# Filler products on TensorE around the norms, and the low part of the expert weights cut in two pieces

## The edit

Norms: four filler products (128x128) after the first two averages of a centred norm, nine ahead of the first powers of one that is not centred (g1o, g2o); 13 bf16 fillers of 512 columns while the constants load, ahead of f1n; 14 fillers in `add_to`, ahead of g2n. Routers of g1 and g2: of the 41 fillers between the steps of DVE the 35 earlier ones go, and 6 stay. Experts with `halves=2` (f1e, f2e): POOL cuts the low part of the next expert's 512 columns in two pieces of 256, at step 0 and step 2, and that of the down weights at step 4 in place of 2. All four expert stages: the low part of the very last step is cut by DVE instead of POOL.

```diff
     with Phase(nc, "load") as p:
         loaded = p.sem("loaded")
         zeroed = p.sem("zeroed")
+        idle = p.ps("idle")
         block = p.block()
+        @block.tensor
+        def _(pe):
+            pe.wait_ge(zeroed, 1)
+            for _ in range(13):
+                pe.matmul(idle[:], sbuf["zero_bf"][:, 0:128], sbuf["zero_bf"][:], start=True, stop=True)
         @block.sync
         def _(sp):
...
         @block.tensor
         def _(pe):
+            def keep_busy(products):
+                for _ in range(products):
+                    pe.matmul(spread[NCH - 1][:, 0:128], sbuf["mean_w"][:], sbuf["ident"][:],
+                              start=True, stop=True)
             def average(n):
                 if n >= 2:
                     pe.wait_ge(centered, n - 1)
...
             if center:
                 average(0)
                 average(1)
+                keep_busy(4)
+            else:
+                keep_busy(9)
             powers(0)
             if center:
                 average(2)
...
     def __init__(self, phase, weights, halves):
-        self.weights = weights
+        self.weights, self.pieces = weights, halves
         self.width, self.down_width = halves * 256, halves * 128
         self.h_high, self.h_low = phase.sb("h_high", [128, T], F32R), phase.sb("h_low", [128, T], F32R)
         self.w = [phase.sb(f"w{s}", [128, self.width]) for s in range(2)]
...
     def load(self, sp, k, slot):
-        sp.wait_ge(self.w_low_done, k + 1)
+        sp.wait_ge(self.w_low_done, self.pieces * (k + 1))
         sp.dma_start(self.w[slot][:], self.weights[bass.ds(k, 1), :, 0:self.width].rearrange(
             "e p c -> (e p) c")).then_inc(self.w_loaded[slot], 16)
         sp.wait_ge(self.down_low_done, k + 1)
...
         act.activation(self.down_high[0][:], self.w_down[0][:], ACT.Copy).then_inc(self.down_high_done, 1)
     def low_of_first(self, pool):
-        pool.sem_inc(self.w_low_done, 2)
+        pool.sem_inc(self.w_low_done, 2 * self.pieces)
         pool.sem_inc(self.down_low_done, 2)
-        self.cut_weights(pool, 0, 0)
+        for piece in range(self.pieces):
+            self.cut_weights(pool, 0, 0, piece)
         self.cut_down(pool, 0, 0)
-        pool.wait_ge(self.w_low_done, 3)
+        pool.wait_ge(self.w_low_done, 3 * self.pieces)
         pool.wait_ge(self.down_low_done, 3)
-    def cut_weights(self, pool, k, slot):
+    def cut_weights(self, pool, k, slot, piece):
+        at = chunk(piece, 256)
         pool.wait_ge(self.w_high_done, k + 1)
-        pool.tensor_tensor(self.w_low[slot][:], self.w[slot][:], self.w_high[slot][:], ALU.subtract
-                           ).then_inc(self.w_low_done, 1)
+        pool.tensor_tensor(self.w_low[slot][:, at], self.w[slot][:, at], self.w_high[slot][:, at],
+                           ALU.subtract).then_inc(self.w_low_done, 1)
     def cut_down(self, pool, k, slot):
         pool.wait_ge(self.down_high_done, k + 1)
...
                     pe.matmul(idle[:], sbuf["mean_w"][:], sbuf["ident"][:], start=True, stop=True)
             for steps_done, products in ([(1, 8), (5, 6), (21, 11), (37, 3), (40, 3)] if softmax_first else
-                                         [(1, 8), (17, 11), (33, 3), (34, 5), (35, 3), (36, 3), (37, 3),
-                                          (40, 3)]):
+                                         [(37, 3), (40, 3)]):
                 pe.wait_ge(vec, steps_done)
                 keep_busy(products)
             pe.wait_ge(combine_done, 1)
...
     pairs = routed // 2
     LEAD, SLOTS = 3, 4
     BY_POOL = 2
-    CUT_AT, CUT_DOWN_AT = 0, 2
+    CUT_AT, CUT_DOWN_AT = 0, 2 * halves
     with Phase(nc, tag) as p:
         y = [p.ps(f"y{n}") for n in range(NCH)]
         gate_up = [p.ps(f"gate_up{s}", [128, 2, NC]) for s in range(2)]
...
         STEP_CREDIT, EXPERT_CREDIT = 2, 2 * steps
         total = routed + (1 if shared else 0)
+        left = steps if shared else 2 * steps
         def place(j):
             return j // steps, (j % steps) // halves, j % halves
+        def last(it, j):
+            return isinstance(it, int) and j == left - 1
         def cut_hidden(engine, it, j):
...
             s = j % SLOTS
             engine.wait_ge(high_done, it * (2 * steps) + j + 1)
             engine.tensor_tensor(low[s][:], hidden[s][:], high[s][:], ALU.subtract
-                                 ).then_inc(low_done[j % BY_POOL == BY_POOL - 1], 1)
+                                 ).then_inc(low_done[j % BY_POOL == BY_POOL - 1 and not last(it, j)], 1)
         def pair_steps(engine, step):
...
         def _(pool):
             def step(it, j, following):
                 slot = (j // steps + 1) % 2
-                if following is not None and j % steps == CUT_AT:
-                    parts.cut_weights(pool, following, slot)
+                if following is not None and j % steps in (CUT_AT, CUT_AT + 2)[0:halves]:
+                    parts.cut_weights(pool, following, slot, (j % steps - CUT_AT) // 2)
                 if following is not None and j % steps == CUT_DOWN_AT:
                     parts.cut_down(pool, following, slot)
-                if j % BY_POOL == BY_POOL - 1:
+                if j % BY_POOL == BY_POOL - 1 and not last(it, j):
                     cut_hidden(pool, it, j)
             pair_steps(pool, step)
...
                 slot, n, half = place(j % (2 * steps))
                 if j % steps == 0:
-                    pe.wait_ge(w_low_done, it * 2 + j // steps + 1 + 2)
+                    pe.wait_ge(w_low_done, it * (2 * halves) + halves * (j // steps + 1 + 2))
                 pe.wait_ge(product_done, it * (2 * steps) + j - 1 + STEP_CREDIT)
                 for which in range(2):
...
                 slot, n, half = place(j)
                 if j % steps == 0:
                     pe.wait_ge(down_low_done, it * 2 + slot + 1 + 2)
-                if j % BY_POOL == BY_POOL - 1:
+                if last(it, j):
+                    pe.wait_ge(low_done[0], it * (2 * steps - 2 * steps // BY_POOL) + j + 2 - (j + 1) // BY_POOL)
+                elif j % BY_POOL == BY_POOL - 1:
                     pe.wait_ge(low_done[1], it * (2 * steps // BY_POOL) + (j + 1) // BY_POOL)
                 else:
                     pe.wait_ge(low_done[0], it * (2 * steps - 2 * steps // BY_POOL) + j + 1 - j // BY_POOL)
...
             for j in range(LEAD):
                 up(0, j)
-            left = steps if shared else 2 * steps
             def step(it, j, following):
                 if not (isinstance(it, int) and j + LEAD >= left):
...
                 if following is not None and j % steps == CUT_DOWN_AT:
                     cut_down(*at)
-            left = steps if shared else 2 * steps
             silu(0, 0)
             pair_steps(act, step)
...
                 dve.wait_ge(product_done, it * (2 * steps) + j + 1 + STEP_CREDIT)
                 dve.tensor_tensor(hidden[s][:], hidden[s][:], share[slot][:, chunk(n)],
                                   ALU.mult).then_inc(hidden_done, 1)
+                if last(it, j):
+                    cut_hidden(dve, it, j)
             pair_steps(dve, step)
             if inner is not None:
...
                 last.then_inc(group_copied, 1)
-def add_to(nc, tag, x, y):
+def add_to(nc, tag, sbuf, x, y):
     with Phase(nc, tag) as p:
         added = p.sem("added")
+        idle = p.ps("idle", [128, 128])
         block = p.block()
+        @block.tensor
+        def _(pe):
+            for _ in range(14):
+                pe.matmul(idle[:], sbuf["mean_w"][:], sbuf["ident"][:], start=True, stop=True)
         @block.vector
         def _(dve):
...
         transform(nc, tag + "h", u, early, "enc_1", h)
         project(nc, tag + "i", [h], early, "enc_2", u, u)
         feature_norm(nc, tag + "j", sbuf, u, u, 0.0)
-        add_to(nc, tag + "k", x, u)
+        add_to(nc, tag + "k", sbuf, x, u)
 def mixture(nc, tag, sbuf, dram, x, h):
```

## What the kernel has to compute

```python
x = x + 0.5 * _L0_ffn_ref(_layernorm(x), ...)   # f1: 8 routed experts (top 2) of inner size 256 and a shared one
x = x + _L0_attn_ref(_layernorm(x), ...)        # a1: causal attention, 16 heads
x = x + 0.5 * _L0_ffn_ref(_layernorm(x), ...)   # f2: as f1
x = x + 0.5 * _L1_ffn_ref(_layernorm(x), ...)   # g1: window attention, then 32 experts (top 4) of inner size 128
x = x + _L1_attn_ref(_layernorm(x), ...)        # b1: encoder block, three norms
x = x + 0.5 * _L1_ffn_ref(_layernorm(x), ...)   # g2: as g1
...
for e in range(E):                              # every expert runs over all tokens, weighted by combine
    y = y + _mlp(xt, w1[e], w2[e], w3[e]) * combine[:, e:e + 1]
```

## Where the time went without the edit

| | before |
|---|---|
| device time, median of 3 runs | 2710.92 us (2704.53 to 2727.85) |
| profiled execution, its own time | 2714.88 us |
| profiled execution, span | 2713.1 us |
| PE busy | 2445.2 us (90%) |
| DVE busy | 2036.8 us (75%) |
| ACT busy | 1424.8 us (53%) |
| POOL busy | 820.0 us (30%) |
| f1e, 42 to 198 us | PE busy 151.84 us of 156.00, granted clock 1.00 |
| a1n, 205 to 225 us | PE busy 17.61 us of 20.00, granted clock 0.74 |
| g1o, 1132 to 1150 us | PE busy 13.68 us of 18.00, granted clock 0.72 |
| g1r, 1150 to 1177 us | PE busy 24.73 us of 27.00, granted clock 0.81 |

### Profiler output for the unedited kernel

How to read it: one execution, slowest core, us unless ns; L and a number is a source line. 1 busy time by engine, 2 the same in 40 slices (tenths; PEclk the granted TensorE clock), 3 DMA queues, 4 the chain that set the end, 5 groups by cost and what they waited for, 6 DMA issues and landing times. The chain is left out here.

```text
span 2713.1 us, 38962 instructions
## 1 busy us (share of the span) xinstructions
PE 2445.2 (90%) x12420; PEld 1467.3 (54%) x12420; DVE 2036.8 (75%) x4038; ACT 1424.8 (53%) x3042; POOL 820.0 (30%) x799
## 2 busy tenths in 40 slices
PE   8995999869988999899996599999669899999998
PEld 6773333247756555488884422222136555467887
DVE  5984877439978999278886288888248899638887
ACT  3553455625521787246665047676521487626665
POOL 3544222215536000046665100000005300016665
PEclk9997899979999999899998789999888999989999
DMA  2213111022212000034442601010222000004443
GB/s 89 83 39 91 32 45 42 6 62 88 79 43 47 1 1 1 11 120 159 148 149 63 165 21 39 22 39 5 43 51 47 5 1 1 9 26 159 154 147 123
DMA packets 104852, 166.68 MB, mean 61 GB/s; under 512 B 55170, under 2 KB 77570, under 8 KB 92850
## 3 DMA queue, kind: packets, MB, share of 16 engines
q1 hardware_dynamic: 87812, 162.77, 19.0%
q10 hardware_dynamic: 16896, 2.10, 0.5%
HBM read 145.36 MB, written 12.78 MB: 58 GB/s over the span
## 5 line engine op out<-in xcount | busy, mean ns | idle before, releaser
L1582 DVE TENSOR_REDUCE b1x_maxima<-b1x_m_bank 128x1 f32<-128x512 f32 x512 | 319.3, 684 | 57.4 <-PE b1x_m_bank L1516 56.6
L1602 ACT ACTIVATE b1x_probs<-b1x_e_bank 128x1024 f32<-128x1024 f32 x256 | 248.3, 1021 | 142.3 <-PE b1x_e_bank L1533 142.2
L1582 DVE TENSOR_REDUCE a1x_maxima<-a1x_m_bank 128x1 f32<-128x512 f32 (+3 forms) x384 | 191.5, 549 | 59.7 <-PE a1x_m_bank L1519 30.9
L1602 ACT ACTIVATE a1x_probs<-a1x_e_bank 128x1024 f32<-128x1024 f32 (+1 forms) x192 | 146.1, 812 | 132.7 <-PE a1x_e_bank L1533 132.5
L1516 PE MATMUL b1x_m_bank<-b1a_k_slot,b1a_q_slot 96*128 96x512 bf16 x512 | 186.7, 404 | 10.8 <-DMA b1a_q_slot<-scratch_q_parts 10.6
L1533 PE MATMUL b1x_e_bank<-b1a_q_slot,b1a_k_slot 128*128 128x512 bf16 x512 | 153.8, 383 | 1.4 <-ACT b1x_probs L1602 0.4
L1516 PE MATMUL a1x_m_bank<-a1a_k_slot,a1a_q_slot 96*128 96x512 bf16 (+3 forms) x384 | 121.3, 354 | 21.1 <-POOL a1x_mask L1467 12.3
L1548 PE MATMUL b1x_o_bank<-b1x_probs,b1a_v_aug 128*32 128x512 f32 x1024 | 136.4, 605 | 0.4 <-ACT b1x_probs L1602 0.4
L572 POOL TENSOR_TENSOR g2e_low<-g2e_hidden,g2e_high 128x512 fp32r<-128x512 f32 x64 | 110.6, 1728 | 85.3 <-ACT g2e_high L687 85.3
L572 POOL TENSOR_TENSOR g1e_low<-g1e_hidden,g1e_high 128x512 fp32r<-128x512 f32 x64 | 110.6, 1728 | 85.3 <-ACT g1e_high L687 85.3
L1516 PEld LDWEIGHTS b1x_m_bank<-b1a_k_slot,b1a_q_slot 96*128 96x128 bf16 x512 | 41.6, 97 | 166.5 <-DVE b1x_maxima L1582 128.9
(11 more groups left out here) (574 smaller groups left out, 6726.6 us busy)
## 6 DMA issues: line engine op xcount, KB each, us to landing
g1e_share<-scratch_combine SPq DMA_DIRECT2D x32, 1024.0 KB, 4.8
g2e_share<-scratch_combine SPq DMA_DIRECT2D x32, 1024.0 KB, 4.8
f1e_share<-scratch_combine SPq DMA_DIRECT2D x9, 1024.0 KB, 4.8
f2e_share<-scratch_combine SPq DMA_DIRECT2D x9, 1024.0 KB, 4.7
g_w<-in_win_experts SPq DMA_DIRECT2D x64, 128.0 KB, 4.4
b1e_window<-scratch_bias_table SPq DMA_DIRECT2D x16, 320.0 KB, 4.7
f_w<-in_moe_w SPq DMA_DIRECT2D x18, 256.0 KB, 4.9
a1a_k_slot<-scratch_k_parts SPq DMA_DIRECT2D x24, 192.0 KB
```

The costliest lines, as they stand in the source:

```text
L1582: dve.tensor_reduce(maxima[:, k0 // NC, col:col + 1], bank[:, 0:width], AX, ALU.max).then_inc(m_taken, 1)
L1602: act.activation(probs[u % 2][:, 2 * pair:2 * pair + 2, 0:width], e_bank[pair][:, :, 0:width], ACT.Exp, scale=scale).then_inc(exp_done, 1)
```

## Expected

TensorE was taken to bound the kernel where the experts run. Experts 8, last steps 1.6 and slow norms 12.5, less 1.5 for fast norms and 4 for routers, gave 16.6 us less: 2694 us, range 2680 to 2710.

## Measured

Faster: a run takes 1.5% less time than it did.

The changed kernel takes 2678.49 us (median of 4 runs, 2671.94 to 2682.39), the kernel before 2712.33 us (median of 4 runs, 2704.53 to 2727.85). The ratio on record is 0.985, 95% interval 0.9822 to 0.9878; the two medians by themselves give 0.9875, near its upper end.

What follows compares the result with a forecast made beforehand.

Steps and rivals of the forecast that it cites:

- the waits on POOL's low parts: In f1e, once per expert at step 1: 2.7 us over the stage, 0.22 us each as a rule, plus restarts.
- the slow norms: Norms at a low clock, spread products of 1061 ns against 592; fillers there gain 12.5 us if all work.
- the last steps of the two stages with 32 experts: In g1e and g2e, DVE cuts the last low part faster than POOL: 0.8 us gained each.
- shorter pieces of the weights help: In f1e and f2e, a piece of 256 columns frees POOL about half a microsecond earlier, enough for the usual wait.
- the experts' wait: In f1e and f2e, waits on POOL with restarts and the last step: 4 us gained each, 8 together.
- what a norm at the low clock costs: Fillers gain 5 us in g2n, 2 each in a1n, g1o and g2o, 1.5 in f1n.
- the norms that were fast: Norms already fast can lose about 0.3 us each to four fillers, 1.5 us together.
- the routers: In g1 and g2, without fillers, transposes and first expert products may run at the low clock: 2 us lost each.
- The strongest way to the other side: Idle routers start first experts at half speed, fillers delay every norm: about 2720 us; slower by over 1%: chance 0.04.

## Afterwards

### Why the prediction was wrong

**The main cause.** The kernel became 33.8 us faster for two reasons of like size, each timed alone. The fillers in front of and inside the norms, with nothing else changed, gave a ratio of 0.9921 (0.9896 to 0.9946), 22.7 us, by keeping TensorE at 2.4 GHz where it ran at 1.2: a norm's spread product took 592 ns instead of 1061, and the mean granted clock of the kernel rose from about 0.94 to about 0.95. The changes in the experts, with no filler changed, gave 0.9931 (0.9905 to 0.9957), 17.4 us. In the trace 12.8 us of them are in the two stages with 9 experts, nearly all of that by removing one stall per expert: 17.30 us became 16.36. The product of the ratios is 0.9853, the change's 0.985. (The two differences add up to more than 33.8 us; they were timed beside other runs of the kernel before, at 2721.16 us instead of 2712.33.)

**The place and direction were right.** The forecast named the waits on POOL's low parts and the slow norms as the two sources, and both are. It also sized the last steps of the two stages with 32 experts well: 1.6 us forecast, 1.7 in the traces. That shorter pieces of the weights help was right by luck, since the reason given for it was another.

**The failed step: the experts' wait was taken at the length of its own row.** The forecast counted 4 us for each of the two 9-expert stages from 0.22 us of wait per expert, a restart and the last step, and explained it with GpSimd (POOL) being busy with the weights. The stages became 7.1 and 6.3 us shorter. POOL was not busy: it had been idle for 1.29 us ahead of the operation that TensorE waited for. VectorE's product of the hidden values with the expert's share ran into POOL's 512-column cut and took 1.80 us instead of 0.69, 3 us after another hold of 1.71 us; the delay then reached TensorE twice, at the next gate-and-up product and at the wait that the profile puts down to POOL. With the 512 columns cut in one piece, but behind the hidden values, VectorE was still held once, for 1.71 us, and the stage took 157.6 us, close to the 156.2 of the change and 5.7 less than before. So the length of the piece is not by itself what costs. That it is the succession of the two holds is argued from the traces and not shown: no run left the hold behind the weights alone, and at the start of the stage, where VectorE has no lead yet, a single hold of 1.78 us did come with a stall. That one well-placed long piece comes within 0.15 us per expert of two short ones is shown by one trace.

**The failed step: what a norm at the low clock costs.** Forecast were 5 us for g2n, 2 each for a1n, g1o and g2o and 1.5 for f1n, less 1.5 for the norms that were fast: 11 us net. In the traces g2n became 7.1, g2o 5.7, a1n 5.0, g1o 4.8 and f1n 1.3 us shorter, and the fast norms took the time of before within 0.1 us, but for 0.9 us more in b1j with its residual sum: 22.9 us net. The rows already had the size: 469 ns more on each of a norm's eight spread products (1061 against 592), and a norm's averages and powers slow down likewise. Comparing the whole of a slow norm with a fast one of the same code (18.2 us in a1n, 13.2 in f2n) would have given 5 us.

**What the trace of before could not tell.** It shows one execution. With the same norm code, f1n took 14.6 us in it and 21.4 in the trace with the experts changed alone; a1n took 18.2 and 13.2. The ten norms took 171.6 and 182.9 us without fillers, 148.7, 152.3, 158.0 and 158.4 us in four traces with all of them. The profile of the changed kernel is the most favourable of these four, so the 22.9 us read from two traces depends on which two are taken, and the 22.7 us timed alone over several runs is the better figure. The load fillers (f1n 13.2 us in all five traces that have them) and those of the residual sum together with the four (g2n 20.0 us in four of four, 23.6 in the one trace without the four) held the clock each time; the nine of g1o and g2o did in one trace, for a part in another and not in three. a1n was fast without fillers as well, so its 5 us are not shown to be theirs.

The Trainium skill, TensorE: Matmul & The Clock Gate, section What's actually happening, says that the low clock is the array's default, which activity lifts, and that the number of slow products at the start differs from run to run of one kernel. The traces agree on both: f1n, the first norm, took 14.6 and 21.4 us in two executions of the same code, and 13.2 us each time that the fillers of the load phase ran ahead of it.

**The failed step: the routers.** The forecast took 4 us off for transposes and first expert products at the low clock. The transposes were slower, 3.22 us instead of 1.91, but the fillers that went had been in the way: queued on TensorE, they ended 1.93 us after VectorE's last step. The clock was back before the experts, whose first step was no slower. In the traces the two routers became 3.8 us shorter. Not all of that need be the removal's: with the fillers put back into the changed kernel the routers took only 0.6 us more, though 47.4 us in all three traces with the old router code, and the time was 0.9867 (0.9832 to 0.9903) of that before. The term was a gain between nearly nothing and 4 us, not a loss of 4.

**The strongest way to the other side** (idle routers drop the clock, fillers delay every norm, 2720 us) did not come: in the router of g1 the granted clock did fall, from 0.78 to 0.69, but while VectorE's chain set the time there, and the first expert products behind it took 0.58 us as before.

### What to carry to other kernels

A wait names the engine that came last, not the one that was late: follow it back through that engine's own idle time before taking its length as the price. Where VectorE and GpSimd both read SBUF, look for VectorE operations that take longer than usual right behind a GpSimd one, and try the long GpSimd operation in another place before making it shorter. Price a stretch at the low clock by a whole stretch of the same code at the full one, and read more than one execution before saying which stretch is slow; fillers must be few enough to end before the engine that they wait out.

### What the hardware showed that was not expected

- VectorE's product of two SBUF operands of 128x512 took 0.69 us alone, 1.23 us started 0.13 us behind a POOL cut of 256 columns, and 1.80 us started 0.04 us behind one of 512. VectorE's product with one operand in PSUM took 0.68 us beside a cut of 512. In f1e and f2e POOL's own cut of 512 columns is recorded with about 1.30 us where a product of VectorE was held behind it and with 1.74 us where none was, but for a few at the edges of the stages.
- The same norms, with unchanged code in them, ran at either clock from one execution to the next: f1n at 592 or 1061 ns per product, g1n and b1j too. Nine fillers before the powers of g1o left it at 592 ns in one execution and at 1061 in three.
- After 7.77 us of idle time on PE in g1r, the six fillers ran at a granted clock of 0.50, the 16 transposes behind them took 3.22 us at 0.56 instead of 1.91 at 1.00, and the 14 fillers behind those took 3.29 us at 1.00, as in the kernel before.
